# Two-layer graph network: first graph's loads and scores, order of the copies in the start, and the last graph's turned rows

## What was changed

The load of graph 0's `x` becomes two halves, one issued by SyncE and one by ScalarE, and the loads of `a` and `beta` go to ScalarE's queue. The scores of graph 0 read the turned row in PSUM and no copy of it is made. In the start, several instructions change places on ScalarE, VectorE and GpSimd: `upper_attT(3)` goes before the second normalising of graph 1, `gT` and `tT` of graph 0 before work for graphs 1 and 2, and the statistics of graph 3 later. In every step, `exp_of_y` precedes all four squares. For the last graph, `g` is turned tile by tile, the sum of squares is turned after it, and parts of its work precede the output of the graph before. The counts of `keep_busy` become 38 for 34 and 36 for 45.

```diff
...
         s2_ps = ps_B[:, 0, :]
-        z_ps, first_z_ps = [ps_B[:, 0, :], ps_B[:, 0, :]], [ps_B[:, 0, :], ps_D[:, 1, :]]
+        z_ps, first_z_ps = [ps_B[:, 0, :], ps_B[:, 0, :]], [ps_D[:, 1, :], ps_C[:, 0, :]]
         Wa_rows = ps_B[:, 1, :].rearrange("p (k c) -> p k c", k=2)
...
         zeroed, consts_made = sem("zeroed"), sem("consts_made")
-        beta_in = sem("beta_in")
+        beta_in, first_half_in = sem("beta_in"), sem("first_half_in")
         Wa_made, Wa_turned = sem("Wa_made"), sem("Wa_turned")
...
 
-            load_x(Graph(0))
+            sp.dma_start(x_sb[0][:, two(0), :], tiled(x[0])[:, two(0), :]).then_inc(first_half_in, DMA)
             sp.dma_start(W_in, tiled(W)).then_inc(W_a_in, DMA)
-            sp.dma_start(a_rows[:], a.rearrange("(k f) o -> (o k) f", k=2).partition_broadcast(P)).then_inc(W_a_in, DMA)
             load_x(Graph(1))
-            sp.dma_start(beta_sb[:], beta.partition_broadcast(P)).then_inc(beta_in, DMA)
             sp.dma_start(Wv_in, tiled(Wv)).then_inc(Wv_landed, DMA)
...
 
-            def sum_squares(b):
+            def sum_squares(b, tiles):
                 wait(pool, sum_sq_turned, b.before)
-                for t in range(1, NT):
+                for t in tiles:
                     pool.wait_ge(squared[t], b.now)
...
                     scale_and_add_beta(3, nxt)
+                if last.index == 0:
+                    moments0(later)
                 if not last.final:
-                    sum_squares(last)
+                    sum_squares(last, (1, 2) if cur.final else (1, 2, 3))
                 if cur:
...
                     moments1(1, cur)
+                    if cur.final:
+                        sum_squares(last, (3,))
                 inverse_norm(last)
...
             scale_and_add_beta(1, g1)
-            lower_h0(0, g2)
             scale_and_add_beta(2, g1)
-            lower_h0(1, g2)
             scale_and_add_beta(3, g1)
             residual(g0)
+            lower_h0(0, g2)
             rel_low(0, g0)
+            lower_h0(1, g2)
             rel_low(1, g0)
             rel_low(2, g0)
-            moments0(g3)
             scale_and_add_beta(0, g2)
...
                     act.wait_ge(s_done, b.now)
-                    act.wait_ge(s2_copied, b.now)
+                    if b.index == 0:
+                        act.wait_ge(s2_turned, 1)
+                    else:
+                        act.wait_ge(s2_copied, b.index)
                 if t > 0 and b.index > 0:
...
                     act.wait_ge(e_done[t - 2], b.now)
-                act.activation((z_ps if b.index else first_z_ps)[t % 2], s2_row[:], ACT.Prelu, bias=s_sb[:, t, 0:1],
+                act.activation((z_ps if b.index else first_z_ps)[t % 2], s2_row[:] if b.index else s2_ps, ACT.Prelu, bias=s_sb[:, t, 0:1],
                                alpha=LEAK).then_inc(z_done[t], 1)
...
                     square(2, last)
-                else:
-                    square(0, last)
                 if last.index:
...
                     square(3, last)
-                else:
-                    square(1, last)
                 if cur:
...
                 if not last.final:
-                    square(2, last)
-                    square(3, last)
+                    for t in range(NT):
+                        square(t, last)
                 if later:
...
             g0, g1, g2 = (Graph(b) for b in range(3))
+            act.dma_start(x_sb[0][:, two(1), :], tiled(x[0])[:, two(1), :]).then_inc(x_in[0], DMA)
+            act.dma_start(a_rows[:], a.rearrange("(k f) o -> (o k) f", k=2).partition_broadcast(P)).then_inc(W_a_in, DMA)
+            act.dma_start(beta_sb[:], beta.partition_broadcast(P)).then_inc(beta_in, DMA)
             normalise0(0, g0)
...
             act.activation(W_hi[:], W_in, ACT.Copy).then_inc(W_hi_done, 1)
-            copy_s2(g0)
             scores(0, g0)
...
             upper_attT(2, g0)
+            upper_attT(3, g0)
             normalise0(1, g1)
-            upper_attT(3, g0)
             upper_h0(0, g1)
...
             normalise1(0, g0)
+            normalise1(1, g0)
             scores(1, g1)
-            normalise1(1, g0)
-            exponent(0, g1)
             upper_gT(0, g0)
             upper_gT(1, g0)
+            exponent(0, g1)
             scores(2, g1)
             exponent(1, g1)
-            upper_h0(0, g2)
-            upper_h0(1, g2)
             scores(3, g1)
+            upper_tT(0, g0)
+            upper_tT(1, g0)
             exponent(2, g1)
             exponent(3, g1)
-            upper_tT(0, g0)
-            upper_tT(1, g0)
             upper_v(0, g0)
...
             upper_attT(1, g1)
+            upper_h0(0, g2)
+            upper_h0(1, g2)
+            upper_attT(2, g1)
             upper_rel(0, g0)
-            upper_attT(2, g1)
             copy_s2(g2)
             scores(0, g2)
+            upper_attT(3, g1)
             upper_rel(1, g0)
-            upper_attT(3, g1)
             scores(1, g2)
...
             upper_mix(1, g1)
-            upper_rel(3, g0)
             scores(3, g2)
             exponent(2, g2)
+            upper_rel(3, g0)
             exponent(3, g2)
...
             def statistics0(b, parts=(0, 1)):
-                dve.wait_ge(x_in[b.slot], b.x_landed)
                 for part, before, now in first_norm(b)[parts[0]:parts[-1] + 1]:
+                    if b.index == 0 and part[0] == 0:
+                        dve.wait_ge(first_half_in, DMA)
+                    else:
+                        dve.wait_ge(x_in[b.slot], b.x_landed)
                     wait(dve, mom0_done, before)
...
                     lower_attT(3, nxt)
+                if cur and cur.final:
+                    lower_gT(0, cur)
+                    lower_gT(1, cur)
                 sum_norms(last)
...
                     project(1, later)
+                if cur and cur.final:
+                    lower_tT(0, cur)
+                    lower_tT(1, cur)
                 output(0, last)
...
                     lower_mix(1, nxt)
-                if cur:
                     lower_gT(0, cur)
...
                     masked_max(0, later)
-                if cur:
+                if nxt:
                     lower_tT(0, cur)
...
             masked_max(1, g1)
-            invert_sum(0, g1)
             lower_gT(0, g0)
             lower_gT(1, g0)
+            invert_sum(0, g1)
             masked_max(2, g1)
...
             masked_max(3, g1)
-            invert_sum(2, g1)
-            project(0, g2)
             lower_tT(0, g0)
             lower_tT(1, g0)
+            invert_sum(2, g1)
             invert_sum(3, g1)
-            project(1, g2)
             lower_v(0, g0)
             lower_attT(0, g1)
+            project(0, g2)
             lower_v(1, g0)
...
             lower_attT(2, g1)
+            project(1, g2)
             rel_mask(1, g0)
...
             rel_mask(2, g0)
-            statistics0(g3)
             masked_max(1, g2)
...
             invert_sum(2, g2)
+            statistics0(g3)
             invert_sum(3, g2)
...
                     pe.wait_ge(elu_x_done[1], b.now)
-                for c in range(CT):
-                    if not b.final:
-                        wait(pe, out_added[c], b.before)
                     for t in range(NT):
...
                             pe.wait_ge(g_done[t // 2], b.now)
-                        tr = pe.transpose(gT_ps(b)[:, c, cols(t)], g[:, t, cols(c)], ident[:])
+                        for c in range(CT):
+                            tr = pe.transpose(ps_C[:, c, cols(t)], g[:, t, cols(c)], ident[:])
+                            if t == NT - 1:
+                                tr.then_inc(g_turned[c], 1)
+                    return
+                for c in range(CT):
+                    wait(pe, out_added[c], b.before)
+                    for t in range(NT):
+                        if t % 2 == 0:
+                            pe.wait_ge(g_done[t // 2], b.now)
+                        tr = pe.transpose(ps_D[:, c, cols(t)], g[:, t, cols(c)], ident[:])
                     tr.then_inc(g_turned[c], 1)
...
                     pe.wait_ge(attT_lo_done[r], 2)
+                if r > 1 and b.final:
+                    pe.wait_ge(out_added[r - 2], b.before)
                 product(rel_ps[r], [both(gT_hi, gT_lo, k, cols(r)) for k in range(CT)],
...
                     out_tile(3, last)
-                    turn_sum_sq(last)
+                    if nxt:
+                        turn_sum_sq(last)
                 if nxt:
...
                     turn_g(cur)
+                    if cur.final:
+                        turn_sum_sq(last)
                 if later:
...
             pe.wait_ge(consts_made, 2)
-            keep_busy(34)
+            keep_busy(38)
             turn_Wa()
...
             turn_s2(Graph(0))
-            keep_busy(45)
+            keep_busy(36)
             g0, g1, g2 = (Graph(b) for b in range(3))
...
             keep_busy(5, ps_C)
```

## The computation

```python
h = jnp.maximum(_layernorm(x), 0.0)
# layer 0: graph attention
hW = h @ W
s1, s2 = hW @ a[:256, 0], hW @ a[256:, 0]
e = leaky_relu(s1[:, :, None] + s2[:, None, :], 0.2) * adj
att = softmax(e, axis=2)
x = x + elu(att @ hW + beta * hW)
# layer 1: masked products of queries and keys, rows scaled to length one
g = jnp.maximum(_layernorm(x), 0.0)
q, k, v = g @ Wq.T, g @ Wk.T, g @ Wv.T
rel = adj.T * (q @ k.T)
rel = rel / norm(rel, axis=2)
x = x + rel @ v
```

## The kernel as it stood

| | before |
|---|---|
| time, median of 3 runs (lowest to highest) | 508.8 us (508.59 to 510.92) |
| profiled execution: time, span | 510.1 us, 508.3 us |
| granted TensorE clock, mean of the span | 0.997 |
| TensorE matmul (PE) busy | 491.9 us (97%) |
| VectorE (DVE) busy | 409.8 us (81%) |
| ScalarE (ACT) busy | 370.0 us (73%) |
| GpSimd (POOL) busy | 354.4 us (70%) |

### Profiler output for the unedited kernel

How to read it: one execution, slowest core, us unless ns; L and a number is a source line. 1 busy time by engine, 2 the same in 40 slices (tenths; PEclk the granted TensorE clock), 3 DMA queues, 4 the chain that set the end, 5 groups by cost and what they waited for, 6 DMA issues and landing times.

```text
span 508.3 us, 10083 instructions
## 1 busy us (share of the span) xinstructions
PE 491.9 (97%) x3213; PEld 443.7 (87%) x3213; DVE 409.8 (81%) x1186; ACT 370.0 (73%) x724; POOL 354.4 (70%) x505
## 2 busy tenths in 40 slices
PE   6989889999999999999999999999999999999997
PEld 5988678998989898998989899898989899898986
DVE  4787778888988888898888888898888879875554
ACT  3669576968879687877878696887968787764443
POOL 3556496695968689595968769595968959492724
PEclk9999999999999999999999999999999999999999
DMA  7301002002020201102020200202020100101011
GB/s 254 99 2 42 2 0 84 3 8 76 2 83 2 84 0 46 40 0 84 2 85 0 84 1 15 70 1 83 2 84 0 43 1 0 44 2 41 1 43 42
DMA packets 18868, 19.78 MB, mean 39 GB/s; under 512 B 768, under 2 KB 18176, under 8 KB 18816
## 3 DMA queue, kind: packets, MB, share of 16 engines
q1 hardware_dynamic: 18816, 19.14, 11.9%
HBM read 10.75 MB, written 8.39 MB: 38 GB/s over the span
## 4 chain that ended last, share of the span: by engine, by line
PE 85%; ACT 5%; DVE 4%; issue 2%; POOL 2%; DMA 2%; SPq 0%; DVEq 0%; ACTq 0%; POOLq 0%
PE ps_C L1014 6%; PE ps_C L1016 6%; PE ps_C L1021 6%; PE ps_D L1080 5%; PE ps_D L1076 5%; PE ps_D L1074 5%; PE ps_A L998 5%; PE ps_A L1123 3%; PE ps_C L968 3%; PE ps_C L972 3%; PE ps_C L973 3%; PE ps_A L968 3%; PE ps_A L972 3%; PE ps_A L973 3%; PE ps_A L1124 3%; PE ps_A L1129 3%
## 5 line engine op out<-in xcount | busy, mean ns | idle before, releaser
L310 POOL TENSOR_TENSOR rel_lo<-rel,rel_hi 128x512 fp32r<-128x512 f32 x64 | 81.7, 1298 | 36.1 <-ACT rel_hi L475 33.8
L302 POOL TENSOR_SCALAR att<-att,row_inv 128x512 f32<-128x512 f32 x64 | 44.7, 698 | 65.1 <-DVE row_inv L692 64.9
L475 ACT ACTIVATE rel_hi<-rel 128x512 fp32r<-128x512 f32 x64 | 40.3, 629 | 21.7 <-DVE rel L739 20.3
L683 DVE CUSTOM_DVE_ANT_0 e<-ps_B,adj_sb 128x512 f32<-128x512 f32 x62 | 42.6, 686 | 12.1 <-ACT ps_B L433 12.1
L415 ACT ACTIVATE g<-x1p,bias,rstd 128x256 f32<-128x256 f32 x64 | 34.9, 594 | 21.7 <-POOL bias L280 21.7
L440 ACT ACTIVATE att<-e,minus_max 128x512 f32<-128x512 f32 x64 | 45.8, 715 | 1.3 <-DVE minus_max L686 1.3
L666 DVE CUSTOM_DVE_ANT_0 h_Wa<-ps_B,h 128x256 f32<-128x256 f32 x128 | 45.4, 419 | 0.8 <-PE ps_B L948 0.7
L433 ACT ACTIVATE ps_B<-s_row,s_sb 128x512 f32<-128x512 f32 x62 | 43.0, 694 | 3.8 <-DVE row_max L683 2.0
L277 POOL TENSOR_TENSOR rstd<-small,minus_half 128x2 f32<-128x2 f32 (+1 forms) x50 | 39.5, 789 | 8.5 <-DVE small L656 4.5
L447 ACT ACTIVATE attT_hi<-ps_A 128x512 fp32r<-128x512 f32 x60 | 32.9, 595 | 15.3 <-PE ps_A L998 15.2
L297 POOL TENSOR_TENSOR h_lo<-h,h_hi 128x512 fp32r<-128x512 f32 x32 | 40.8, 1294 | 2.8 <-ACT h_hi L409 2.8
(11 more groups left out here) (151 smaller groups left out, 1594.1 us busy)
## 6 DMA issues: line engine op xcount, KB each, us to landing
x_sb<-in_x SPq DMA_DIRECT2D x16, 512.0 KB, 4.8
out<-y_out SPq DMA_DIRECT2D x15, 512.0 KB, 3.2
adj_sb<-in_adj SPq DMA_DIRECT2D x1, 1024.0 KB, 10.0
out<-y_out SPq DMA_DIRECT2D x2, 256.0 KB, 2.2
w_stage<-in_L_gnn_W SPq DMA_DIRECT2D x1, 256.0 KB, 3.8
a_rows<-in_L_gnn_a SPq DMA_DIRECT2D x1, 256.0 KB, 6.3
w_stage<-in_L_gnn_Wv SPq DMA_DIRECT2D x1, 256.0 KB, 7.7
w_stage<-in_L_gnn_Wq SPq DMA_DIRECT2D x1, 256.0 KB, 9.8
```

The source lines that it names most:

```text
L302: pool.tensor_scalar(att[:, t, :], att[:, t, :], row_inv[:, t:t + 1], 1.0, ALU.mult, ALU.mult).then_inc(scaled[t], 1)
L310: pool.tensor_tensor(rel_lo[:, t, :], rel[:, t, :], rel_hi[:, t, :].bitcast(F32), ALU.subtract).then_inc(rel_lo_done[t], 1)
L683: dve.tensor_tensor_reduce(e[:, t, :], (z_ps if b.index else first_z_ps)[t % 2], adj_sb[:, t, :], 1.0, LOWEST, ALU.mult, ALU.max, row_max[ ...
```

## Measured

Run time went up by 1.1%.

| | before | changed |
|---|---|---|
| time, median (lowest to highest) | 509.66 us (508.59 to 510.92) | 516.47 us (515.68 to 516.92) |
| profiled execution: time, span | 510.1 us, 508.3 us | 516.92 us, 515.1 us |
| granted TensorE clock, mean of the span | 0.997 | 0.987 |
| PE busy | 491.9 us (97%) | 496.9 us (96%) |

The ratio is 1.0112, 95% interval 1.0078 to 1.0146: slower by 1.1%, where 504.0 us was forecast. The median of before is 0.9 us above the 508.8 us given ahead of the prediction because a fourth run has joined the three.

The account below looks back on a forecast made before the run. The prediction took TensorE, busy 97% of the span, to bound the kernel. First stage 1.2 us, second 1.2 us, third 1.2 and 1.2 us, tail zero: 4.8 us off 508.8 us gives 504.0 us, range 501.3 to 506.6 us.

Parts of the forecast that it names:

- TensorE sets the time and all gain lies in the start: Whole kernel: TensorE is busy 97% of the span, with nearly all waits in the first 75 us and around the last graph.
- two loads fewer ahead of Wv bring it 0.6 us earlier: First stage: two loads, about half a microsecond of issue each, leave SyncE's queue ahead of Wv; 0.6 us gained.
- the copy of the turned row goes for 0.6 us: First stage, later in the chain through Wv: the copy of the turned row disappears; 0.6 us gained.
- the early attT copy takes away the wait of 1.6 us: Second stage: last attT copy ahead of a graph 1 normalising ends TensorE's 1.6 us wait for attT_lo; 1.2 us counted.
- both stages: First stage (Wv's landing and the turned row's copy), 1.2 us, and second stage (early last attT copy), 1.2 us.
- tT earlier and the products of s later take away 1.2 us of waits for attT_lo: Third stage, graph 0's second layer: gT and tT earlier, project later remove most of 0.9 and 0.7 us waits; 1.2 us.
- the moved statistics fill VectorE's gaps and, with exp(y) ahead of the squares, save 1.2 us at x1p: Third stage: TensorE's 2.3 us of waits for x1p follow a stretch with VectorE gaps, which moved statistics fill; 1.2 us gained.
- the order of squares gives nothing in the steps: From about 75 us to the last graph TensorE hardly waits, so reordering the squares there should give nothing.
- the tail where zero was forecast: Last graph: three transposes before the first gT copy replace two; sums of squares start later but one leaves the path; zero.
- strongest case to the other side: Some 14 steps: sums of squares end after TensorE wants to turn them, 0.6 us each; 8.4 us cost, kernel 512.4 us.

## Looking back

### Why the prediction was wrong

Forecast were 504.0 us and a gain; measured were 516.47 us against 509.66 us, a loss of 1.1%. Below, the stretches lie between marks that all the kernels have: the product for G (of the weights Wq and Wk), and each graph's mix, its product of att and h.

**Main cause.** VectorE makes the products s of graph 2 (s1 and s2 of each node, from `project`) too late for TensorE. The change moved the first half of `project` of graph 2 behind v_lo and attT_lo and the second behind the first masked rel, but TensorE still turns s2 of graph 2 ahead of the second rel tile. TensorE takes its instructions in order, so it waited 4.17 us for s_sb, until 54.09 us, and its granted clock was then 0.51 from 54.1 to 59.0 us. With these products put back alone, the stretch from the product for G to the mix of graph 1 took 22.3 us instead of 27.0 us, and the kernel 511.8 us. With the wait kept but filled with 32 transposes of the identity, the stretch took 24.7 us: of the 4.7 us, 2.3 us were the halved clock and 2.4 us the wait. With only TensorE's turn of s2 moved later, the stretch took 23.8 us and the kernel 513.8 us. The Trainium skill names the mechanism in TensorE: Matmul & The Clock Gate, section What's actually happening: the clock is gated by how busy the engine has been recently. The trace agrees: a clock of 0.51 after the idle stretch, and 0.62 us instead of 1.08 us for the same four transposes once it was filled.

**Second cause.** The statistics of graph 3 are late too, on VectorE and on GpSimd: VectorE had them at 70.63 us, and GpSimd took them up only at 72.49 us, behind two scalings of att. Which of the two moves costs more was not tried. VectorE's aggregate of graph 4 waited 1.95 us for rstd of graph 3, x1p came late, TensorE waited 2.91 us, until 75.82 us, and then had a clock of 0.59. With these statistics and moments back alone, the stretch between the mixes of graphs 1 and 2 took 19.0 us instead of 22.7 us, and the kernel 512.0 us.

**Third cause.** All four squares of rel now stand behind exp(y) and take ScalarE 2.18 us in a row, which delays the attT copies: twelve waits of TensorE for attT_lo, 2.1 us in all, and 0.6 us in the tail. With the old order of squares alone the kernel took 512.5 us; by the stretches the order costs 3.2 us.

With all three back the kernel took 503.75 us against 510.14 us. So the rest of the change gains 6.4 us (95% interval 3.8 to 6.6 us), and the three orders cost 4.7, 3.7 and 3.2 us, 11.6 us by the stretches. That 503.75 us lies close to the forecast of 504.0 us is chance: two of the forecast's terms rested on orders that are undone in this kernel.

Point by point:

- *That TensorE sets the time and all gain lies in the start:* right about where the gain is. With the three orders undone, 6.2 us of the 6.6 us by which its span of 501.7 us is shorter than the 508.3 us of before are reached by 66.65 us, where TensorE turns the first att tile of graph 2 (72.84 us before). By the product for G it is 3.3 us, and that part depends on the clock in the start, which differs between executions: from 7 to 14 us it was 0.83 in the profile of before and 1.00 in this one (see the last section).
- *That two loads fewer ahead of Wv bring it 0.6 us earlier:* wrong. It was issued 1.06 us earlier (2.22 us against 3.28 us) and took 8.73 us instead of 7.71 us; it landed at 10.95 us against 10.99 us. In the six experiments, which have the same start, TensorE turned Wv at 10.80 to 11.44 us, against 11.04 us before. The prediction had noted that the same bytes must still land, and counted a gain all the same.
- *That the copy of the turned row goes for 0.6 us, and that the early attT copy takes away the wait of 1.6 us:* right in both. ScalarE's first score of graph 0 starts 1.02 us after TensorE starts to turn the row, where it was 1.80 us; the wait of 1.6 us is no longer listed, and from this first score to the product for G pass 18.10 us instead of 19.12 us. The product for G itself starts 1.41 us earlier in the changed kernel's profile, and 1.2 to 3.3 us earlier in those of the experiments, where 2.4 us were forecast for both stages. VectorE's statistics of graph 2 between the two mix_lo left a wait of 0.4 us for mix_lo, as was suspected.
- *That tT earlier and the products of s later take away 1.2 us of waits for attT_lo:* this step failed. These waits did go, and the first rel tile started 14.8 us after the product for G instead of 15.7 us. But the sum looked only at what VectorE's delayed work had stood in front of, not at who needs that work: TensorE's turn of s2. That turned a gain of 1.2 us into a loss of 3.25 us against before. The gain did not need the late products: with them back in their old place one wait of 1.0 us for attT_lo returned, and the stretch still took 22.3 us against 23.7 us before.
- *That the moved statistics fill VectorE's gaps and, with exp(y) ahead of the squares, save 1.2 us at x1p:* failed in the same way. The waits for x1p grew from 2.3 us to 3.2 us, because the next statistics need GpSimd's result of the moved ones. With statistics and squares both in their old places they were 0.9 us, so what shortens them is neither of the two changes that the prediction named.
- *That the order of squares gives nothing in the steps:* wrong by 2.25 us, plus 0.55 us in the tail where zero was forecast. TensorE's freedom from waits before was read as slack on ScalarE, but how much slack there was before attT was not looked up: in the step at 103 us ScalarE waited 0.70 us for TensorE ahead of attT, less than the 1.0 us added (2.18 us of squares behind exp(y) instead of 1.15 us). The prediction's strongest case to the other side, that TensorE would wait for the sums of squares in some 14 steps and lose 8.4 us, named the right change with the wrong mechanism: no wait of TensorE for them is listed in the steps.

### What to carry to other kernels

When an instruction is moved later on one engine, look up every reader of what it writes, and where that reader stands in the order of its own engine: an in-order engine that reaches the reader early holds up everything behind it. A long wait on TensorE can be paid twice: after the 4.17 us here the clock was half, and of the 4.7 us lost 2.3 us were that. A bundle of reorderings is best taken apart stretch by stretch between marks that both kernels have; here a gain of about 6 us lay hidden under 11.6 us of losses.

### What was not expected of the hardware

The same code in the first 14 us had different clocks in different executions. In the changed kernel's profile the first 38 fillers (transposes of the identity) took 5.72 us, TensorE then idled 1.96 us for Wa, and the clock from 7 to 14 us was 0.80. With the products of s back, whose first 40 us are the same code, the fillers took 7.01 us, the idle time was 0.62 us, and the clock 1.00:

```profile
7.00:14.00 7.00, 3.89 (x22) 3.42 (x20) 5.42 (x29) 3.28 (x7) 3.07 (x4) 0.80 0.98 339
```

```profile
7.00:14.00 7.00, 5.26 (x46) 4.78 (x45) 5.42 (x29) 4.12 (x9) 3.10 (x4) 1.00 0.96 335
```

The product for G started at 33.05 us and 31.30 us. The seven profiles with this start fall into two groups. In three the fillers took 5.7 to 6.1 us, TensorE then idled 1.6 to 2.0 us, the clock from 7 to 14 us was 0.80 to 0.85, and the product for G started at 32.7 to 33.3 us. In four they took 6.8 to 7.1 us, the idle time was 0.5 to 0.9 us, the clock 1.00, and the start at 31.2 to 31.8 us. So fillers that run fast leave a longer gap, and in all seven profiles the longer gap goes with the lower clock and the later product for G; that the gap is the cause was not tried. This spread is why stretches between marks were used to size each loss: by the medians, 516.47 us less 511.82, 512.04 and 512.5 us, the single reversals gain 4.7, 4.4 and 4.0 us, by the stretches 4.7, 3.7 and 3.2 us. The three single reversals were profiled with the early product for G and the changed kernel with the late one. Why the fillers run at different rates was not settled; the profile gives a clock of 1.00 from 1.5 to 7 us in both groups.

It was also new that a wait of 2.9 us is followed by a clock of 0.59 where the waits of 1.67 us and 0.67 us at the same place before left it at 1.00:

```profile
73.00:78.00 5.00, 4.33 (x37) 4.10 (x37) 4.65 (x13) 3.84 (x8) 3.74 (x9) 1.00 0.00 0
```

In the four experiments that kept this wait (2.89 to 2.92 us) the clock fell too: over the 4.2 us behind it to 0.50, 0.59 and 0.60, and to 0.78 with the products of s back, where the transposes right behind the wait still took 0.66 us and the slow ones came 2.3 us later. With TensorE's turn of s2 moved later, the wait of 2.14 us that ended at 56.53 us left the clock at 1.00 up to 69 us. So waits of the same length at the same place cost different amounts in different kernels.
